# Where the layer norm of an attention level's destination rows is computed

### What does this kernel compute?

```python
h = jnp.maximum(_layernorm(x, axis=-1), 0.0)      # mean and variance of each row of 128
q = (x @ qw + qb)[dst]; k = (x @ kw + kb)[src]; v = (x @ vw + vb)[src]
logits = sum(q * k, per head) / sqrt(32)
e = exp(logits - segment_max(logits, dst)[dst])
out = segment_sum(v * e / (segment_sum(e, dst)[dst] + 1e-16), dst)
return out + x @ sw + sb                          # level 1, then relu, then level 2
```

### Which lines change?

The statistics (`bn_stats`) of the gathered destination rows are taken in the dense stage, from the tile `ends`, and kept for all 49 groups in `row_stats`. At the start of the first attention level the scales and shifts of all 196 row tiles are made at once, six VectorE operations and one square root on ScalarE. In the level's loop the statistics, the scale and the shift of each group are gone; ScalarE's step `h` reads scale and shift at columns of the kept tiles. The other places keep their values.

```diff
...
+    ends_read = ph.each("ends_read", primed=True)
...
             def step(k, i, u, wd): 
-                if k == 51:
+                if k == 402:
+                    dve.wait_ge(*gathered[u].done(i))
+                    ph.stand(dve)
+                    for t in range(T):
+                        ins = dve.bn_stats(kept["row_stats"][:, bass.ds(ph.up(i, u) * T + t, 1), :].rearrange(
+                            "p o f -> p (o f)"), ends[u][:, t, :])
+                    ins.then_inc(ends_read[u].sem, 1)
+                elif k == 51:
...
                 if k == 205:
                     pl.wait_ge(*ends_out[u].before(i))
+                    pl.wait_ge(*ends_read[u].before(i))
...
 # ATTEND_PLACES, first level: "root": 208, "stats": 253 and "scale": 372 are gone
...
+class RowNorm:
+    def vector_steps(self, dve):
+        st, part, step = self.stats, self.part, self.step
+        dve.memset(self.eps[:, :], EPS).then_inc(step, 1)
+        dve.tensor_tensor(part[:, 0, :], st[:, :, 1], st[:, :, 4], ALU.add).then_inc(step, 1)
+        dve.tensor_tensor(part[:, 1, :], st[:, :, 1], st[:, :, 4], ALU.subtract).then_inc(step, 1)
+        dve.tensor_tensor(part[:, 2, :], st[:, :, 2], st[:, :, 5], ALU.add).then_inc(step, 1)
...
+        dve.wait_ge(self.root, 1)
+        dve.reciprocal(self.scale[:, :], self.deviation[:, :]).then_inc(step, 1)
+        dve.wait_ge(step, 7)
+        dve.scalar_tensor_tensor(out=self.shift[:, :], in0=part[:, 0, :], scalar=-0.5, in1=self.scale[:, :],
+                                 op0=ALU.mult, op1=ALU.mult).then_inc(step, 1)
+    def scalar_root(self, act):
+        act.wait_ge(self.step, 6)
+        act.activation(self.deviation[:, :], self.part[:, 4, :], ACT.Sqrt, bias=self.eps[:, :]
+                       ).then_inc(self.root, 1)
+    def scalar_apply(self, act, g, dst, src):
+        for j in range(T):
+            ins = act.activation(dst[:, j, :], src[:, j, :], ACT.Relu, bias=self.shift[:, bass.ds(g * T + j, 1)],
+                                 scale=self.scale[:, bass.ds(g * T + j, 1)])
+        return ins
...
 # attend, first level
-                elif k == place["root"]:
+                elif k == place.get("root"):
                     norm.gpsimd_scale(pl, u, i, 0, minus_half)
...
                     act.wait_ge(*turned[u].before(i))
-                    norm.scalar_apply(act, u, i, 0, dst[u], x_row[u], signal=dst_in[u].sem)
+                    act.wait_ge(*x_in[u].at(i))
+                    ph.stand(act)
+                    row_norm.scalar_apply(act, ph.down(i, u), dst[u], x_row[u]).then_inc(dst_in[u].sem, 1)
...
-                elif k == place["stats"] and first:
-                    dve.wait_ge(*x_in[u].at(i))
-                    norm.vector_stats(dve, u, i, 0, x_row[u])
-                elif k == place["stats"]:
+                elif k == place.get("stats"):
                     dve.wait_ge(*mixed_ready[u].at(i))
                     norm.vector_stats(dve, u, i, 0, mixed[u])
```

More of the change, by code:

```diff
@@ L1002 @@
 ATTEND_PLACES = (
-    {"span": 8, "gs0": 36, "gs1": 106, "x": 123, "gs2": 163, "root": 208, "gs3": 213, "stats": 253, "h": 347,
-     "scale": 372, "evD": 386, "turnS": 402, "turnD": 408, "evS": 431, "mask": 443, "qev": 448, "k": 462,
+    {"span": 8, "gs0": 36, "gs1": 106, "x": 123, "gs2": 163, "gs3": 213, "h": 347, "evD": 386, "turnS": 402, "turnD": 408, "evS": 431, "mask": 443, "qev": 448, "k": 462,
      "q": 481, "diff": 485, "lgev": 532, "lg": 544, "parts": 558, "qk": 561, "pow": 574, "mx": 600, "v": 630,
@@ L1013, with __init__ @@
 )
+class RowNorm:
+    def __init__(self, ph, kept):
+        self.stats = kept["row_stats"]
+        self.eps = ph.sb("row_eps", [P, 1])
+        self.part = ph.sb("row_part", [P, 5, NG * T])
+        self.deviation, self.scale, self.shift = (
+            ph.sb(f"row_{n}", [P, NG * T]) for n in ("deviation", "scale", "shift"))
+        self.step, self.root = ph.sem("row_step"), ph.sem("row_root")
+    def vector_steps(self, dve):
[4 more added lines that the diff above has]
+        dve.tensor_tensor(part[:, 2, :], st[:, :, 2], st[:, :, 5], ALU.add).then_inc(step, 1)
+        dve.wait_ge(step, 4)
+        dve.scalar_tensor_tensor(out=part[:, 3, :], in0=part[:, 1, :], scalar=0.25, in1=part[:, 1, :],
+                                 op0=ALU.mult, op1=ALU.mult).then_inc(step, 1)
+        dve.wait_ge(step, 5)
+        dve.scalar_tensor_tensor(out=part[:, 4, :], in0=part[:, 2, :], scalar=1.0 / D, in1=part[:, 3, :],
+                                 op0=ALU.mult, op1=ALU.add).then_inc(step, 1)
+        dve.wait_ge(self.root, 1)
+        dve.reciprocal(self.scale[:, :], self.deviation[:, :]).then_inc(step, 1)
+        dve.wait_ge(step, 7)
+        dve.scalar_tensor_tensor(out=self.shift[:, :], in0=part[:, 0, :], scalar=-0.5, in1=self.scale[:, :],
+                                 op0=ALU.mult, op1=ALU.mult).then_inc(step, 1)
+    def scalar_root(self, act):
[7 more added lines that the diff above has]
+        return ins
 def attend(nc, w, s, level, kept):
@@ L1039, in attend @@
     x_row = x1_f = h_f = norm = None
-    x_row, norm = ph.sbs("x_row", [P, T, D]), Norm(ph, roots=2)
-    if not first:
+    x_row = ph.sbs("x_row", [P, T, D])
+    if first:
+        row_norm = RowNorm(ph, kept)
+    else:
+        norm = Norm(ph, roots=2)
         same, carry_rows, carry = ph.sbs("same", [P, GROUP], BF16), ph.sb("carry_rows", [P, D]), ph.sb("carry", [P, P])
@@ L1124, in _ @@
         def _(pl):
-            pl.memset(minus_half[:, :], -0.5).then_inc(half_set, 1)
-            pl.wait_ge(half_set, 1)
             if not first:
+                pl.memset(minus_half[:, :], -0.5).then_inc(half_set, 1)
+                pl.wait_ge(half_set, 1)
                 pl.indirect_dma_start(carry_rows[:, :], None, s["table"][level],
@@ L1216, in _ @@
             act.wait_ge(zeros_set, 4)
+            if first:
+                row_norm.scalar_root(act)
+                act.wait_ge(row_norm.step, 8)
             def step(k, i, u):
@@ L1274, in _ @@
                 dve.memset(z, 0.0).then_inc(zeros_set, 1)
+            if first:
+                row_norm.vector_steps(dve)
             dve.wait_ge(weights_in, loaded)
@@ L1348, in step @@
                                       ).then_inc(mixed_ready[u].sem, 1)
-                elif k == place["stats"] and first:
-                    dve.wait_ge(*x_in[u].at(i))
-                    norm.vector_stats(dve, u, i, 0, x_row[u])
-                elif k == place["stats"]:
+                elif k == place.get("stats"):
                     dve.wait_ge(*mixed_ready[u].at(i))
                     norm.vector_stats(dve, u, i, 0, mixed[u])
-                elif k == place["scale"]:
+                elif k == place.get("scale"):
                     norm.vector_shift(dve, u, i, 0)
@@ L2227, in gnn @@
                      for n in ("dst_rows", "put_rows", "src_rows", "src_ids", "dst_ids", "slot_rows")})
+        kept["row_stats"] = stack.enter_context(nc.sbuf_tensor("kept_row_stats", [P, NG * T, 6], F32))
         kept["carry_rows"] = stack.enter_context(nc.sbuf_tensor("kept_carry_rows", [P, 1], I32))
```

### What did one profiled run look like?

How to read it: one execution, slowest core, us unless ns; L and a number is a source line. 1 busy time by engine, 2 the same in 40 slices (tenths; PEclk the granted TensorE clock), 3 DMA queues, 4 the chain that set the end, 5 groups by cost and what they waited for, 6 DMA issues and landing times. The chain is left out here.

```text
span 4401.0 us, 72013 instructions
## 1 busy us (share of the span) xinstructions
PE 3631.9 (83%) x19261; PEld 2537.6 (58%) x19261; DVE 3137.8 (71%) x8009; ACT 2396.0 (54%) x5541; POOL 2905.4 (66%) x2636
## 2 busy tenths in 40 slices
PE   2999999999995888688897998775656667779997
PEld 2777778888873555455554555553334456445554
DVE  4888888999974999699993332555654445679997
ACT  2787778888863888466662222443333334334443
POOL 2777777777764888466656541776767777565565
PEclk9999999999997999899998999677877667899998
DMA  2676665555542333355555663665536444444443
GB/s 56 175 189 186 180 177 195 192 195 192 196 169 80 116 110 113 116 183 180 179 162 191 190 188 111 206 197 155 151 107 197 141 140 149 155 77 81 85 81 45
DMA packets 362408, 658.79 MB, mean 150 GB/s; under 512 B 75406, under 2 KB 139587, under 8 KB 362236
## 3 DMA queue, kind: packets, MB, share of 16 engines
q1 hardware_dynamic: 220876, 453.63, 32.0%
q0 software_dynamic: 91968, 113.47, 13.4%
q10 hardware_dynamic: 49392, 89.94, 5.5%
HBM read 300.04 MB, written 359.48 MB: 150 GB/s over the span
## 5 line engine op out<-in xcount | busy, mean ns | idle before, releaser
L1388 POOL DMA_INDIRECT sage_rows<-table,kept_src_rows x392 | 383.7, 979 | 283.6 <-issue 111.1
L1388 POOL DMA_INDIRECT gcn_rows<-table,kept_src_rows x392 | 391.4, 999 | 139.0 <-issue 119.2
L2059 POOL DMA_INDIRECT out_x<-relational_total,relational_add_row x196 | 316.2, 1613 | 214.2 <-DMA out_x<-relational_total,relational_add_row 137.0
L707 PE MATMUL dense_bank<-dense_w_lr,dense_g_f 128*128 128x128 f32 (+1 forms) x3136 | 369.1, 276 | 12.8 <-ACT dense_g_f L778 7.7
L707 PEld LDWEIGHTS dense_bank<-dense_w_lr,dense_g_f 128*128 128x128 f32 (+1 forms) x3136 | 359.9, 192 | 15.5 <-ACT dense_g_f L778 8.7
L2135 ACT ACTIVATE relational_weighed<-relational_low,relational_coef 128x128 f32<-128x128 f32 x784 | 218.9, 376 | 198.1 <-PE relational_low L2100 198.1
L319 ACT ACTIVATE dense_h<-dense_xr,dense_norm_shift,dense_norm_scale 128x128 f32<-128x128 f32 (+1 forms) x784 | 311.2, 481 | 1.1 <-DVE dense_norm_shift L296 1.1
L1417 DVE TENSOR_TENSOR_SCAN sage_sums<-run_mask,sage_sums,sage_bank 128x512 f32<-128x512 f32 (+1 forms) x98 | 125.4, 1280 | 227.2 <-PE sage_bank L336 223.7
L904 POOL DMA_INDIRECT row_of_node<-kept_slot_rows,kept_put_rows x196 | 195.1, 995 | 107.9 <-DVE dense_rate_b L837 58.1
L336 PE MATMUL gcn_bank<-gcn_ident,gcn_rows 128*128 128x128 f32 x392 | 80.6, 342 | 219.4 <-DVE gcn_rows L1405 219.3
L273 DVE BATCH_NORM_STATS2 dense_norm_stats<-dense_xr 128x6 f32<-128x128 f32 x1176 | 241.0, 278 | 28.7 <-issue 27.0
(11 more groups left out here) (294 smaller groups left out, 10417.1 us busy)
## 6 DMA issues: line engine op xcount, KB each, us to landing
table<-dense_h SPq DMA_DIRECT2D x144, 512.0 KB
table<-dense_tab SPq DMA_DIRECT2D x144, 512.0 KB
attend_x_row<-slots_x_rows SPq DMA_DIRECT2D x98, 256.0 KB, 2.9
table<-attend_row SPq DMA_DIRECT2D x98, 256.0 KB
sage_x_f<-slots_x_f SPq DMA_DIRECT2D x98, 256.0 KB, 3.5
table<-sage_row ACTq DMA_DIRECT2D x98, 256.0 KB
slots_x_f<-sage_next_x ACTq DMA_DIRECT2D x98, 256.0 KB
gcn_own<-table SPq DMA_DIRECT2D x98, 256.0 KB, 2.8
```

What stands on the lines that cost most here:

```text
L707: ins = pe.matmul(bank[u][:wd, j, :], g[:, j, :wd], w_lr[:, c, side * D:(side + 1) * D], start=(c == 0), stop=(c == 1))
L1388: pl.indirect_dma_start(self.rows[u][:, t, :], None, self.table, bass.IndirectOffsetOnAxis(ap=self.idx[:, self.ph.down(i, u), t:t + 1], ax ...
L2059: pl.indirect_dma_start(out, bass.IndirectOffsetOnAxis(ap=add_row[u][:, t:t + 1], axis=0), total[u][:, t, :], None, compute_op=ALU.add).th ...
```

### What were the times without the change?

| | |
|---|---|
| time, median of 3 runs | 4420.08 us (4404.29 to 4422.18) |
| span of the profiled execution | 4401.0 us |
| TensorE busy, of the span | 3631.9 us (83%) |
| VectorE busy | 3137.8 us (71%) |
| GpSimd busy | 2905.4 us (66%) |
| ScalarE busy | 2396.0 us (54%) |
| first and last statistics of level 1 begin | 1371.9 and 1756.7 us |
| first and last gathers of the destination rows begin | 101.0 and 1325.1 us |

### Did it help?

New time over old: 1.1394, so slower.

The change made the kernel slower: 5021.38 us against 4415.66 us in the medians, 605.7 us more. The ratio on record is 1.1394, with a 95% interval of 1.1369 to 1.142; the two medians alone divide to 1.137. The profiled execution's span is 5013.6 us against 4401.0 us, 612.6 us more.

| stage, and how it is bounded | before, us | after, us | difference |
|---|---|---|---|
| up to the dense stage's last output addition | 1346.4 | 1975.4 | +629.0 |
| from there to the first gather of attention level 1 | 15.2 | 14.9 | -0.3 |
| first attention level, to the first gather of the second | 442.7 | 414.9 | -27.8 |
| second attention level, to the first gather of the next layer | 534.5 | 537.6 | +3.1 |
| the rest | 2062.2 | 2070.8 | +8.6 |

A forecast was written before the change was run, and what follows sets the result against it. VectorE and GpSimd were taken to bound the first attention level together, with TensorE full in the dense stage. A gain of 32 us less a dense-stage loss of 4 us gave 28 us less: 4392 us, range 4370 to 4416 us.

The forecast's parts named there:

- The attention level is bound by VectorE and GpSimd together: First attention level: both engines full at about 8.05 us a group; about 7.4 us expected after, 32 us less over 49 groups.
- The term that was mis-sized: First attention level: GpSimd loses the power and the addition before it, about 1.35 us a group, and keeps about 6.7 us.
- the 6.0 counted: First attention level: VectorE loses four statistics and six small operations, 2.0 us a group, and keeps about 6.0 us.
- the new bound: First attention level: ScalarE and TensorE keep about 7.0 us a group each, which then bounds the period.
- The statistics cost the dense stage 4 us: Dense stage: statistics add 1.1 us a group but mostly fill VectorE's idle time ahead of an addition; loss 4 us.
- The way to the other side: Dense stage: rows land late or VectorE's extra work reaches TensorE's order in every group, 54 us; kernel about 4442 us.
- The one-off operations at the start of the level: Start of the first attention level: these operations stay hidden behind the pipeline's fill.

### Why was the prediction wrong?

The main cause of the 606 us is a wait that the change put on VectorE, an engine which the stage can't do without. In the dense stage VectorE now stands, ahead of the moved statistics, until the last of the four gathers of destination rows has landed: 587.7 us in 48 groups. GpSimd issues that gather behind an addition that itself waits for VectorE's output addition near the end of the round (one group of 1024 nodes), so that the two engines take turns instead of working side by side: a round took 38.9 us in place of about 24.5. The wait put alone into the kernel before, without any statistics, cost 600.1 us in the dense stage and gave 5008.66 us in all, in one run. The whole change with only that gather issued earlier took 4445.65 us.

- **The attention level is bound by VectorE and GpSimd together, and taking the norm out of its loop shortens the period from 8.05 to about 7.4 us, 32 us in all: right, and a little large.** The period became 7.6 us and the level 27.8 us shorter, where 32 us had been forecast. The term that was mis-sized is GpSimd's: it was to keep 6.7 us a group and kept 7.1. Its gathers became shorter (1.095 to 0.976 us), but its subtraction went from 1.36 to 2.17 us. For another 0.5 us a group it waited for VectorE, which kept 6.5 us and not the 6.0 counted. ScalarE and TensorE, named as the new bound, reached 93%.
- **The statistics cost the dense stage 4 us, as they mostly fill idle time of VectorE ahead of an addition: wrong, and the step that failed.** It priced the work of the step and put its wait for the four gathers at nothing, without a reason; the wait measured 587.7 us. The last gather's place, 363, does stand ahead of 402 in the written order, but places say in what order one engine works, not when two engines stand at the same place; GpSimd was held back by VectorE's own output addition. The work itself was priced a little high, at 1.1 us a group as four times one operation's mean: the four overlap and took 0.87 us.
- **The way to the other side, late rows, had been named, but priced as the statistics' 1.1 us a group, 54 us.** A late row costs the wait, 12 to 14 us a group, and not the work behind it.
- **The one-off operations at the start of the level are hidden: right.** There are seven on VectorE besides a memset, not six as the text on the change has it, and one on ScalarE. From the dense stage's last output addition to ScalarE's first application of a scale in the level it took 29.0 us before and 27.4 us after.

The wait's price stood in the trace of the kernel before. SyncE, which issues the stores, stored the same rows from the same place in its own order, 402, behind the same wait. Its queue's waits between 200 and 1200 us of the kernel before:

```profile
SPq L235 <- DMA dense_ends<-in_x,kept_dst_ids: 370.5, 40, 11.2
SPq L235 <- ACT dense_h L319: 365.5, 64, 12.4
```

That is 9.3 us in each of 40 groups. VectorE comes to its own place 402 at another time than SyncE, but this can be read there too. The first line is VectorE's last step ahead of place 402, the second the store of the rows that it would wait for:

```profile
821.55 1.22 DVE L840 TENSOR_TENSOR dense_tab<-dense_bank,dense_rate_row 128x1024 f32<-128x1024 f32 x1
...
834.28 0.33 SPq L674 DMA_DIRECT2D slots_x_rows<-dense_ends  x1
```

From the end of the one to the start of the other it is 11.5 us. Put on VectorE with 24.5 us of period and 2 to 3 us to spare, such a wait costs nearly its whole length: alone it measured 600.1 us. An estimate from these lines, 49 times 9.3 to 11.5 us or some 450 to 560 us, would have been the forecast's order of size.

Two other things stand apart. TensorE's granted clock was 0.84 of full speed in the mean between 800 and 1000 us, where it was 1.00 before. It fell inside the wait: from 812 to 824 us TensorE stood idle, and the clock went from 1.00 (2.4 GHz) to 0.50 (1.2 GHz). With only the last gather issued earlier, the same work at the same place, it was 0.97, and with the wait alone 0.82, so it goes with the wait and not with the added work. How much of the 606 us the lower clock adds was not tried. And without any wait for rows the change still doesn't pay: with the statistics at a place where the rows have landed the kernel took 4422.58 us against 4411.74 us, as the dense stage then loses 34.6 us and the attention level gains 27.0 us. Why this work costs 34.6 us there was not settled.

The Trainium skill, "Trainium Architecture — The Big Picture", section "What this means for kernel authors", calls the engines independent processors and says that a matmul on TensorE doesn't block a copy on VectorE unless a semaphore is put between them. This case's runs agree as to the semaphore: VectorE's wait for the gathers, added without any operation behind it, lengthened the dense stage by 600.1 us.

### What carries over to other kernels?

Before work is moved behind a wait, look up who waits at that point already, even an engine or queue that is far off the critical path, and read how long: the wait's length is the price on an engine that has no time to spare. Then follow the thing waited for back to its issue, and see whether the issuing engine is itself held by the engine that would wait; if so, the two take turns. Two remedies were measured here, an earlier issue and a later place, and each took the wait away, though neither made the change pay (4445.65 and 4422.58 us against 4411.74 us).

### What did the runs show of the hardware that was not expected?

VectorE's small operations were stretched beside GpSimd's additions. In the kernel after, VectorE's operation on 8 elements a partition that begins together with a GpSimd addition takes as long as that addition, where the same operation takes 0.17 us otherwise:

```profile
798.23 2.35 POOL L904 TENSOR_TENSOR dense_xr<-dense_xr,dense_rate_b 128x1024 f32<-128x1024 f32 x1 [16.04 <-ACT dense_h L319]
798.24 2.37 DVE L283 SCALAR_TENSOR_TENSOR dense_norm_part<-dense_norm_part 128x8 f32<-128x8 f32 x1
...
804.03 0.17 DVE L283 SCALAR_TENSOR_TENSOR dense_norm_part<-dense_norm_part 128x8 f32<-128x8 f32 x1
```

In the kernel before, too, such operations stand out in the dense stage, 600 to 1000 us: two kinds of the same shape differ fourfold in the mean. One such operation, from 812.04 us, took 2.34 us and ended with a GpSimd addition that ran from 811.95 us for 2.40 us.

```profile
L276 DVE TENSOR_TENSOR dense_norm_part<-dense_norm_stats 128x8 f32<-128x8 f32 x65 | 45.1, 693 | 2.2
...
L277 DVE TENSOR_TENSOR dense_norm_part<-dense_norm_stats 128x8 f32<-128x8 f32 x65 | 10.6, 164 | 0.0
```

So part of VectorE's busy time there is GpSimd's, and a share of 91% says less about VectorE's work than it seems. The Trainium skill, "SBUF — State Buffer", section "SBUF: two separate sides", tells of a pair of ports that VectorE and GpSimd share under an exclusive lock, held for a whole instruction. The trace agrees with it in length, 2.37 us beside 2.35 us, though no run here took GpSimd's addition away.
